# Context keys as 128-row blocks, context products moved between stages, row-tiled projection tails

### Which function is being tuned?

```python
B, N, C, H, M, CC = (8, 256, 320, 20, 120, 192)    # M as given by ctx_768
def fq_sym(x, bits=8):
    qmax = 2.0 ** (bits - 1) - 1.0
    delta = jnp.maximum(jnp.max(jnp.abs(x)), 1e-08) / qmax
    return jnp.clip(jnp.round(x / delta), -qmax - 1.0, qmax) * delta
def fq_zero(x, bits=8):
    levels = 2.0 ** bits - 1.0
    delta = jnp.maximum(jnp.max(x), 1e-08) / levels
    return jnp.clip(jnp.round(x / delta), 0.0, levels) * delta
def attention(x, ctx, Wq, Wk, Wv, Wo, bo, heads):
    q, k, v = fq_sym(x @ Wq), fq_sym(ctx @ Wk), fq_sym(ctx @ Wv)
    # split in 20 heads of 16
    scores = jnp.einsum('bhnd,bhmd->bhnm', q, k) * dh ** (-0.5)
    w = fq_zero(jax.nn.softmax(scores, axis=-1))
    out = jnp.einsum('bhnm,bhmd->bhnd', w, v)
    return out @ Wo + bo
x = x + attention(layer_norm(x), layer_norm(x), Wq1, Wk1, Wv1, Wo1, bo1, heads)
x = x + attention(layer_norm(x), ctx, Wq2, Wk2, Wv2, Wo2, bo2, heads)
x = x + geglu_ff(layer_norm(x))
```

### What was edited?

`project`: the 64 tail channels are held twice, in rows 0 to 63 and 64 to 127, as is their weight; two products of the tail then use the two halves of the array. The six results of a batch go to three units of two banks. Context products: of the 13 that were at steps of `l0s_statistics` (steps 0 to 3 and 81 to 89), two are made ahead of that stage's first transposes, five at steps 1, 3, 83, 84 and 86, and six at the start of `l0s_apply`. `l0s_statistics`: the second pass goes 7 steps behind, not 9. `l0c_statistics`: the turned keys are laid in blocks, zero outside of their head's 32 rows, so that one product of 128 rows and 480 columns makes the scores of four heads, and the second pass uses all 128 rows as well; a batch has five steps (lag 5) in place of ten. VectorE lays the blocks in four copies per batch. Twelve small products are added ahead of its first transposes. `l0c_apply` uses the blocks too. GpSimd clears only the slots' unused columns of batch 0, writes its ones later and orders its work otherwise in `l0c_statistics`.

```diff
+        super().__init__(P, None, gb, tail_twice)
...
-                last = self.P.nc.tensor.transpose(out[0:CKS[k], n * N + t * 128:n * N + (t + 1) * 128],
-                                                  self.xn[:, t, sum(CKS[:k]):sum(CKS[:k + 1])], self.P.G.ident[:, :])
+                last = self.P.nc.tensor.transpose(out[0:self.used[k], n * N + t * 128:n * N + (t + 1) * 128],
+                                                  self.xn[:, t, k * 128:k * 128 + self.used[k]], self.P.G.ident[:, :])
...
-    G.ctx_k_turned = sb("ctx_k_turned", [128, B, QT, M], BF16)
+    G.ctx_blocks = sb("ctx_blocks", [128, 4, QT, PER_TILE, M], BF16)
...
+PROJECTED = [((0, 0), (1, 0)), ((2, 0), (0, 1)), ((1, 1), (2, 1))]
...
-        qkv = lambda n: G.psum[:, (n % 2) * 1536:(n % 2 + 1) * 1536].rearrange("p (w n) -> p w n", n=512)[:, :, 0:C]
+        unit = lambda c: G.psum[:, c * 1024:(c + 1) * 1024].rearrange("p (s n) -> p s n", s=2)[:, :, 0:C]
...
+                nc.gpsimd.memset(G.ctx_blocks[:, :, :, :, :], 0.0)
...
-                    for t in range(HALVES):
-                        n = i * HALVES + t
-                        if n >= 2:
-                            pe.wait_ge(*copied.at(i - 1, t + 1))
-                        for part in range(3):
-                            for k, ck in enumerate(CKS):
-                                last = nc.tensor.matmul(qkv(n)[:, part, :], norm.channels(i, k, t),
-                                                        w[0:ck, k, part * C:(part + 1) * C],
-                                                        start=k == 0, stop=k == 2)
+                    for c, products in enumerate(PROJECTED):
+                        if i >= 1:
+                            pe.wait_ge(*copied.at(i - 1, c + 1))
+                        for s, (part, t) in enumerate(products):
+                            for k, ck in enumerate(CKS[:-1]):
+                                nc.tensor.matmul(unit(c)[:, s, :], norm.channels(i, k, t),
+                                                 w[0:ck, k, part * C:(part + 1) * C], start=k == 0, stop=False)
+                        for s, (part, t) in enumerate(products):
+                            r = s * TAIL
+                            last = nc.tensor.matmul(unit(c)[:, s, :], norm.channels(i, 2, t, r),
+                                                    w[r:r + TAIL, 2, part * C:(part + 1) * C],
+                                                    start=False, stop=True, tile_position=(r, 0))
                         last.then_inc(projected.sem, 1)
-                        if t == 0 and i + 1 < B:
+                        if c == 0 and i + 1 < B:
                             transpose(i + 1)
-                pe.wait_ge(*copied.at(B - 1, 1))
                 pe.wait_ge(G.quant_loaded, 16 * 8)
                 for c in range(EARLY_CONTEXT):
+                    pe.wait_ge(*copied.at(B - 1, c // 2 + 1))
                     project_context(nc, G, G.psum[:, c * 512:(c + 1) * 512], c // 2, c % 2).then_inc(context_ready, 1)
...
-                        act.wait_ge(*projected.at(i, t + 1))
-                        nc.scalar.activation(stores[:, :, n * C:(n + 1) * C], qkv(n), ACT.Copy) \
-                            .then_inc(copied.sem, 1)
+                    for c, ((p0, t0), (p1, t1)) in enumerate(PROJECTED):
+                        at = (i * HALVES + t0) * C
+                        act.wait_ge(*projected.at(i, c + 1))
+                        if t0 == t1:
+                            nc.scalar.activation(stores[:, p0:p1 + 1, at:at + C], unit(c), ACT.Copy) \
+                                .then_inc(copied.sem, 1)
...
-SCORE_LAG = 9
-SHIFT_TILES = [(0, 1), (2, 3), (4,)]
 E_UNITS = 8
-
-
-EARLY_CONTEXT = 3
+WARM_CROSS = 12
+
+
+EARLY_CONTEXT, START_CONTEXT, LATE_CONTEXT = 3, 2, 6
...
+    AT_ONCE = 2 if own_kv else PER_TILE
+    SPAN = HEADS // AT_ONCE
+    STEPS = B * SPAN
...
+            TOGETHER, LAG = 4, 7
+            products = lambda g: [[(u, half) for u in range(4 * g, 4 * g + 4)] for half in range(2)]
+            shift_tiles, shift_places, turn_places = [(0,), (1, 2), (3, 4)], [4, 8, 12], [5, 6, 7, 9]
         else:
-            units = [[(4 * j + r, 0), (4 * j + 4 + r, 0)] for j in (0, 2) for r in range(PER_TILE)]
-            units += [[(4 * (QT - 1) + r, 0)] for r in range(PER_TILE)]
-            unit_step = list(range(8)) + [8, 8, 9, 9]
-        U, QUADS = len(units), len(units) // 4
-        units_at, emitted = {}, []
+            units = [[(h, 0), (h + 1, 0)] for h in range(0, HEADS, 2)]
+            unit_step = [u // 2 for u in range(len(units))]
+            TOGETHER, LAG = 2, 5
+            products = lambda g: [[(u, a) for u in (2 * g, 2 * g + 1) for a in range(2)]]
+            shift_tiles, shift_places, turn_places = [(0, 1, 2), (3, 4)], [4, 6], [2, 3, 5]
...
-            free = [0, 1, 2, 3] + list(range(81, 90))
-            for n, c in zip(free, range(EARLY_CONTEXT, 2 * B)):
+            for n, c in zip((1, 3, 83, 84, 86), range(EARLY_CONTEXT + START_CONTEXT, 2 * B - LATE_CONTEXT)):
...
+                    if not own_kv:
+                        return nc.tensor.matmul(G.psum[:, n % 2 * 1024 + t * 512:n % 2 * 1024 + t * 512 + PER_TILE * keys],
+                                                q_turned[:, i % 2, p, t * 128:(t + 1) * 128],
+                                                blocks(i)[:, p].rearrange("p c m -> p (c m)"), start=True, stop=True)
...
+                    if not own_kv:
+                        return nc.tensor.matmul(exp_bank(i * U + u)[0:key_parts, n * N:(n + 1) * N],
+                                                blocks(i)[:, j, h % PER_TILE, :], shifted[:, i % 2, j, :],
+                                                start=True, stop=True)
...
+                if own_kv:
+                    for n in range(START_CONTEXT):
+                        c = EARLY_CONTEXT + n
+                        project_context(nc, G, G.psum[:, 1024 + n * 512:1536 + n * 512], c // 2, c % 2) \
+                            .then_inc(context_ready, 1)
+                else:
+                    P.keep_warm(pe, WARM_CROSS)
+                pe.wait_ge(q_cleared, 1)
...
-                    return copy(G.ctx_k_turned[:, i, js[0]:js[-1] + 1, :].rearrange("p j n -> p (j n)"),
-                                turned[:, 0:len(js) * M])
+                    for c in range(PER_TILE):
+                        r = c * SLOT
+                        last = copy(blocks(i)[r:r + SLOT, :, c, :],
+                                    turned[r:r + SLOT, 0:QT * M].rearrange("p (j m) -> p j m", m=M))
+                    return last
...
+                                last = nc.tensor.matmul(unit(n)[0:kk, a, k * N:(k + 1) * N], k_turned(i, r, j, k),
+                                                        q_turned[r:r + SLOT, i % 2, j, :], start=True, stop=True,
+                                                        tile_position=(r, 0))
+                            else:
+                                last = nc.tensor.matmul(unit(n)[0:kk, a, k * N:(k + 1) * N], k_turned(i, r, j, k),
+                                                        q_turned[:, i % 2, j, :], start=True, stop=True)
...
+                def contexts(first, last):
+                    for n in range(first, last):
+                        c = 2 * B - LATE_CONTEXT + n
+                        project_context(nc, G, G.psum[:, n * 512:(n + 1) * 512], c // 2, c % 2).then_inc(context_ready, 1)
+
+                if own_kv:
+                    contexts(0, 4)
                 pe.wait_ge(*shifts_ready.at(0, 1))
                 pe.wait_ge(*set_up.at(0, 2))
                 bank_use(0, "q", 0)
+                if own_kv:
+                    contexts(4, LATE_CONTEXT)
...
+                    for n in range(LATE_CONTEXT):
+                        c = 2 * B - LATE_CONTEXT + n
+                        act.wait_ge(context_ready, n + 1)
+                        copy((G.ctx_k, G.ctx_v)[c % 2][0:M, c // 2, :], G.psum[0:M, n * 512:n * 512 + C]) \
+                            .then_inc(context_read, 1)
+                        if n == 3:
+                            queries_out(0, 0)
...
+def tail_twice(w):
+
+    w[TAIL:2 * TAIL, 2] = w[0:TAIL, 2]
+    return w
```

More of the change, by code:

```diff
@@ L999, with __init__ @@
 class TurnedNorm(Norm):
-    def __init__(self, P, gb, copies):
-        super().__init__(P, None, gb)
+    def __init__(self, P, gb, copies, tail_twice=False):
+        super().__init__(P, None, gb, tail_twice)
         self.copies = copies
@@ L1008, in __init__, with channels @@
         self.turned_ready = P.event("turned_ready", 2)
-    def channels(self, i, k, t):
-        return self.turned[0:CKS[k], i % self.copies, k, t * 128:(t + 1) * 128]
+    def channels(self, i, k, t, first=0):
+        return self.turned[first:first + CKS[k], i % self.copies, k, t * 128:(t + 1) * 128]
     def transpose(self, pe, i, ks, out):
@@ L1022, in gain_and_shift @@
         for n, k in enumerate(ks):
-            ck = CKS[k]
```

(58 more changed lines are left out.)

124 lines of the change are left out of this document (75 added, 49 removed).

### What did one profiled run look like?

How to read it: one execution, slowest core, us unless ns; L and a number is a source line. 1 busy time by engine, 2 the same in 40 slices (tenths; PEclk the granted TensorE clock), 3 DMA queues, 4 the chain that set the end, 5 groups by cost and what they waited for, 6 DMA issues and landing times. The chain is left out here.

```text
span 988.2 us, 15570 instructions; the slowest of 8 cores (980.2 to 988.2 us)
## 1 busy us (share of the span) xinstructions
PE 855.7 (87%) x5616; PEld 463.5 (47%) x5616; DVE 484.2 (49%) x978; ACT 444.5 (45%) x953; POOL 196.0 (20%) x431
## 2 busy tenths in 40 slices
PE   5999979999986899998699996899987989968986
PEld 3455433333331344444344442565655666645753
DVE  2444267888707677773644442413435322532522
ACT  0111206888857567661255555220652610282350
POOL 1000045767303001010645531001001000000100
PEclk9999956999995699997555555799999999689997
DMA  9100000000000000000700000202007050500000
GB/s 243 49 1 0 1 0 2 2 2 2 2 1 0 2 1 1 1 1 0 233 3 1 2 1 1 91 16 83 1 1 232 4 141 2 148 1 1 1 1 14
DMA packets 10138, 31.81 MB, mean 32 GB/s; under 512 B 2768, under 2 KB 6384, under 8 KB 9296
## 3 DMA queue, kind: packets, MB, share of 16 engines
q1 hardware_dynamic: 9776, 29.34, 10.0%
q10 hardware_dynamic: 288, 1.48, 0.6%
HBM read 30.48 MB, written 0.33 MB: 31 GB/s over the span
## 5 line engine op out<-in xcount | busy, mean ns | idle before, releaser
L1622 DVE TENSOR_REDUCE max_all<-units 128x4 f32<-128x1024 f32 (+1 forms) x160 | 149.3, 940 | 60.5 <-PE units L1492 59.2
L1594 ACT ACTIVATE l0s_statistics_E<-units,scalars 128x512 f32<-128x512 f32 x160 | 105.4, 688 | 23.3 <-PE units L1507 22.4
L1879 ACT ACTIVATE l0s_apply_E<-units,scalars 128x1024 f32<-128x1024 f32 x80 | 87.4, 1117 | 32.5 <-PE units L1796 32.5
L1173 PE MATMUL units<-l0s_wqkv_sb,project_turned 128*128 128x320 f32 (+1 forms) x288 | 96.1, 463 | 1.5 <-DVE project_turned L1024 1.5
L1594 ACT ACTIVATE l0c_statistics_E<-units,scalars 120x512 f32<-120x512 f32 (+1 forms) x96 | 57.2, 617 | 48.0 <-PE units L1507 46.8
L1507 PE MATMUL units<-l0s_statistics_shifted,arena 32*128 32x256 bf16 x320 | 62.1, 283 | 8.6 <-ACT l0s_statistics_E L1594 8.6
L1960 DVE TENSOR_SCALAR l0s_apply_E_int<-l0s_apply_E 128x1024 bf16<-128x1024 f32 x80 | 54.9, 687 | 29.7 <-ACT l0s_apply_E L1879 28.4
L1173 PEld LDWEIGHTS units<-l0s_wqkv_sb,project_turned 128*128 128x128 f32 (+1 forms) x288 | 46.7, 187 | 47.9 <-issue 40.3
L1197 ACT ACTIVATE arena<-units 128x960 f32<-128x960 f32 x16 | 15.5, 972 | 100.8 <-PE units L1173 100.8
L1507 PE MATMUL units<-l0c_statistics_shifted,ctx_k_turned 32*120 32x256 bf16 x160 | 52.5, 433 | 1.7 <-ACT l0c_statistics_E L1594 1.7
L1519 PE MATMUL units<-l0s_statistics_E,l0s_statistics_ones 128*32 128x256 f32 x640 | 53.8, 409 | 0.0
(11 more groups left out here) (375 smaller groups left out, 1504.5 us busy)
## 6 DMA issues: line engine op xcount, KB each, us to landing
arena<-in_l0f_w SPq DMA_DIRECT2D x1, 3840.0 KB, 16.0
weights<-in_l1f_w SPq DMA_DIRECT2D x1, 3840.0 KB, 15.9
x_sb<-in_x SPq DMA_DIRECT2D x1, 1920.0 KB, 18.7
arena<-in_l0f_w SPq DMA_DIRECT2D x1, 1600.0 KB, 19.6
weights<-in_l1f_w SPq DMA_DIRECT2D x1, 1600.0 KB, 19.7
arena<-in_l_wo SPq DMA_DIRECT2D x1, 1600.0 KB, 10.4
l0s_wqkv_sb<-in_l0s_wqkv ACTq DMA_DIRECT2D x1, 1440.0 KB, 10.0
weights<-in_l1s_wo SPq DMA_DIRECT2D x1, 800.0 KB, 7.9
```

The costliest lines, as they stand in the source:

```text
L1173: last = nc.tensor.matmul(qkv(n)[:, part, :], norm.channels(i, k, t), w[0:ck, k, part * C:(part + 1) * C], start=k == 0, stop=k == 2)
L1594: nc.scalar.activation(E[0:key_parts, m % E_UNITS, 0:cols], exp_bank(m)[0:key_parts, 0:cols], ACT.Exp, scale=S[0:key_parts, SCORE:SCORE + ...
L1622: nc.vector.tensor_reduce(G.max_all[:, i * HALVES:(i + 1) * HALVES, 2 * p:2 * p + 2].rearrange("p t h -> p h t"), scores_of(n), AX.X, ALU. ...
L1879: nc.scalar.activation(E[0:kk, n % BUFFERS], unit(n)[0:kk, :, 0:KT * N], ACT.Exp, scale=S[0:kk, SCORE:SCORE + 1]).then_inc(exp_ready.sem, 1)
```

### What were the times without the change?

| what | value |
|---|---|
| time, median of 3 runs | 990.13 us (988.09 to 1036.32) |
| the profiled execution, its time and span | 989.97 us, span 988.2 us |
| PE, DVE, ACT, POOL busy | 855.7, 484.2, 444.5, 196.0 us |
| `project`, first to last product of its weights | 17.8 to 118.0 us |
| `l0s_statistics`, first scores, last scores, last sums | 129.0, 266.1, 291.7 us |
| `l0s_apply`, first scores | 304.3 us |
| `l0c_statistics`, first scores, last scores, last sums | 477.7, 592.6, 606.6 us |

### What did the forecast say?

TensorE was taken to bound the touched stages: 990 less 10 (projections), 10 (context products and two fewer steps) and 31 (cross statistics) gives 939; a few more for a warmer start made it 935 us, range 914 to 972.

### Did it help?

Slower: a run takes 0.8% more time than it did.

The changed kernel took 1000.13 us (median of 16 runs) against 992.44 us for the kernel before (16 runs): ratio 1.008, 95% interval 1.0051 to 1.0108. It is slightly slower, by less than 2%; 935 us was forecast. Ratios, intervals and all medians from here on leave out runs in which one die ran disturbed; without them the changed kernel's median is 998.3 us (12 runs), and that value is used in differences. The profiled execution took 1001.58 us, with a span of 999.8 us on its slowest core.

What follows compares the result with a forecast made beforehand.

Steps and rivals of the forecast that it cites:

- about 2 us for two fewer steps: Self statistics: the second pass two steps less behind saves about 2 us, counted with the moved products' 8 us.
- The cross statistics: There, full-row products raise the clock from 1.2 to 2.4 GHz; a batch takes about 10.5 us, not 14.4: 31 off.
- The projections: In the projections, a paired 64-row tail pass costs about two thirds of a single one: 11 us off, taken as 10.
- The context products: Six of nine at the self statistics' end move, mostly into the gap: 8 us, 10 with two fewer steps.
- The strongest way to the other side: Cross statistics stay at 0.50 (+24 us), projections give nothing, moved products overrun the gap by 8: about 1012; slower 0.04.
- a few more: A warmer start of the stages around the cross statistics may take a few us more off the summed 939.

### Why was the prediction wrong?

It forecast 935 us (914 to 972), about 6% faster, and the kernel took 1000.13, 0.8% slower than before (992.44, ratio 1.008, 1.0051 to 1.0108). One step of it failed, and it outweighed the gains of all the others.

- **The step that failed** is the one that put the second pass going seven steps behind, not nine, down as a saving of "about 2 us for two fewer steps", and took it that the self statistics (the stage of scores and their sums with the block's own tokens as keys) would otherwise run as before, at a granted clock of 1.00. The schedule of that pass sets the clock. With only the lag and its chunk places set back to those of before, the changed kernel took 934.82 us. This part of the change costs 63.5 us against the changed kernel's 998.3 (the median of the twelve runs that count in the ratio), and the stage is 214.0 us long with it and 148.7 without. Put alone into the kernel before, it took the time from 991.62 to 1061.11 us.
- **The main cause of the measured outcome** is that the self statistics no longer hold the full clock: mean granted clock 0.59 over the stage against 0.89. It has two parts. The seven steps cost 50 us (998.3 less 947.9 us with nine steps and the new places): a chunk of queries that is turned in step 8 or 12 is due in the next step, TensorE waits 1.24 us for ScalarE's copy, and within about 3 us the clock is back at 1.2 GHz. In the changed kernel's trace this is so in all 32 stretches at 1.00 in the stage. Four meaningless products put into each of these waits brought the kernel to 951.82 us; nearly as many at steps without a wait brought it only to 993.9. Not all of the 50 us is clock: with the waits filled and the clock at 1.00 a batch took 18.0 us, and 16.7 with nine steps and the same places, which gives an estimate of 10 us over eight batches for the waits' own length. The change also turns the chunks in other groups and at other steps. The other 13 us (947.9 less 934.8) come from that regrouping, with which the clock rises 10 to 57 us later, depending on the core, and then holds until the scores end.
- **The cross statistics** (the same stage with the context as keys) were forecast to rise to 2.4 GHz, with 10.5 us for a batch in place of 14.4, and to gain 31 us. They ran at 1.00, a batch took 10.5 us (first to last scores 84.3 us over eight), and the stage gained 33.9 (128.9 to 95.0 us). This came as forecast, in the clock and in the size. No run kept the clock down with the wide products, so which share of the gain is the clock's was not shown. VectorE, at 14.9 of 20 us, is now nearly as full as TensorE at 17.0.
- **The projections** were put at 10 us and gave 18.0 (last product at 118.0 and now 100.0 us). The mechanism, tails of 64 channels paired in the two halves of the array, was right and the size too small. The estimate took a single tail pass at the mean of 0.336 us and a pair at two thirds of that each. But full-row passes took 0.28 us after the change, and the old order of six passes took 2.0 us, which leaves 0.44 for a tail pass by itself; paired, it takes 0.19. For 96 tail passes that is 24 us (an estimate from these figures); TensorE's busy time fell by 20.7 (100.2 to 79.5), and one new wait of 2.97 us for VectorE took part of that back. The Trainium skill, "TensorE: Matmul & The Clock Gate", section "Part 3: Packing small matmuls — row/col tiling", says that products in different row groups run at the same time, with one weight load pulled ahead under the other's product. By that rule, a pair costs little more than one of its products, and the traces agree: the two passes of a pair start 0.01 us apart, and four passes take 0.74 us.
- **The context products** moved out of the self statistics were put at 10 us with the two steps of lag. With nine steps they gave about that without those: the stage was 148.7 us and not 162.7, while the gap ahead of it grew by about 1.4 and the one behind it by 2.7, which leaves 10. Of the 14.0 us in the stage, 6.3 lie behind the last scores, where the forecast looked. The other 7.7 lie ahead of them, where the clock also rose earlier (28 us after the first scores, before 36), and what part of them the moved products have no run took apart.
- **The strongest way to the other side** was sought in the cross statistics, in copies and in the gap. The self statistics, in which the largest timing change was made, had no rival at all. A row that bore on it was there: TensorE waited at most 0.5 us at a time there before, and the change puts chunks at places 8 and 12 with uses at 9 and 13.

With nine steps the kernel took 934.82 us, which is the number forecast. That is partly luck: in its profile the span was 62.0 us shorter than before (988.2 to 926.2 us), where the sum had 51 and "a few more".

The Trainium skill, "TensorE: Matmul & The Clock Gate", section "A second HAM failure mode: psum-queue depth-cycling", tells of a kernel in which TensorE "micro-idles between MM groups frequently enough" that its clock swings between the two levels. By that rule the self statistics should swing once short waits stand in them, and the changed kernel's trace agrees: 1.00 from 182 to 188 us, 0.50 before and after, with a wait of 1.24 us in between. The waits of up to 0.46 us in the kernel before left its clock at 1.00.

What stays open is what lets the clock rise. With the second pass eight steps behind and the new places TensorE was busy 96 to 100% of the time with waits of 0.44 us at most from 200 to 250 us, and seven of eight cores stayed at 0.50 from 130 to 300 us (1014.63 us). With an even number of steps between them the scores and the second pass of one step use the same rows of the array, with an odd one different rows. The two schedules do differ at the same clock: at 0.50 a batch took 27.5 us with eight steps, 25.0 with nine and the same places, and 26.7 with seven, two waits of 1.03 us included. Whether that is what keeps the clock down no run took apart.

### What carries over to other kernels?

A software-pipelined kernel on TensorE can owe its clock to its slack. Before a lag (the number of steps by which one pass follows another) is shortened, look up for each chunk in which step it is made and in which it is used, and leave room for the copy by another engine between them. Here two steps of lag promised 2 us and, with the chunks moved to fit them, cost 63.5. When a stage that a change hardly touches gets longer with the same busy time on the other engines, read its granted clock in 2 us windows before anything else; and to test such a cause, fill the wait with work that nobody needs: if the kernel gets faster, it was the clock. Put the same work elsewhere as well, to see that it is the wait that matters.

### What did the runs show of the hardware that was not expected?

- In the changed kernel every stretch at a granted clock of 1.00 in the self statistics (32 on seven cores) ended 1.2 to 2.1 us after a wait of 1.24 us, and so did all 40 in the kernel before with the change's schedule, within 2.2 us. Waits of up to 0.46 us, between the scores of the kernels that kept the clock, ended none. With extra products at other steps some waits of 1.24 us left the clock at 1.00 too.
- Busy time at half clock is no sign of a rise to come: with eight steps of lag TensorE was 96 to 100% busy from 170 to 210 us, and on seven of eight cores the clock did not rise before the scores ended.
- A float32 tail pass of 64 rows between full-row ones cost more (0.44 us, worked out from six passes in 2.0 us) than a full-row pass (0.28 us) of the same 320 columns.
- Useless products made a kernel faster, 951.82 us against 998.3.
